# A second buffer for the fronts' high and low parts, and unread full passes of TensorE ahead of the relative attention

## Chip, core and metric

The kernel runs on one core of a Trainium2 chip. The metric is the device time of one execution in microseconds (us).

## What is computed

Two transformer layers over x of 2 batches x 1024 tokens x 128 features, 16 heads of 8 features. Reference, cut:

```python
x = x + _L0_attn_ref(_layernorm(x, axis=-1), L0_attn_Wqkv, L0_attn_Wo)      # rotary attention
x = x + _L0_ffn_ref(_layernorm(x, axis=-1), ...)                            # shared + 7 routed experts
x = x + _L1_attn_ref(_layernorm(x, axis=-1), ...)                           # plain attention with biases
x = x + _L1_ffn_ref(_layernorm(x, axis=-1), ...)                            # relative attention, then 32 experts
...
bd = bd_full[:, :, jnp.arange(Ss)[:, None], rel]
att = jax.nn.softmax((ac + bd) * scale, axis=-1)
```

## The kernel before, in words

Every engine runs its own hand-written program; semaphores tie them together. Ten stages follow each other: front 0, attention 0, front 1, experts 0, front 2, attention 1, front 3, the relative attention, front 4, experts 1. All engines meet only after stages 3, 4, 9 and 10; elsewhere one stage runs into the next.

**A front** takes the 2048 tokens in four groups g of 512 (g // 2 is the batch, g % 2 the half of its 1024 tokens). Fronts 0, 2 and 3 make queries, keys and values for the attention that follows. For one group: VectorE (DVE) normalises the rows (`layernorm`, in which ScalarE makes a square root), TensorE (PE) transposes them (L524), ScalarE (ACT) copies the result to `xTs` (L1333, L1336), and PE multiplies with `w_qkv`: keys and queries (L564), then values (L567). Front 0 adds the rotation on DVE (L1008 to L1018). Then keys and queries are split in a high and a low part, which together carry more bits than one rounded number does. ACT writes the high part to the tile `hl` (keys L1297, L1305, L1307; queries L1300, L1311, L1314), POOL (front 0) or DVE (fronts 2 and 3, L1034 to L1042) subtracts and writes the low part to `hl`. SyncE (SP) then issues three DMAs `q_stack<-hl` (L323) and three `k_stack<-hl` (L333) to the two stacks in device memory. `hl` exists once: before ACT writes the high part of group g it waits on `stk_out` and `stq_out` until all stores of the groups before have landed. What stands behind that wait in ACT's order: the copy of the values (L1318, front 2 has it on DVE), the next `xTs`, the next square root. DVE's order in a front is rows of g+1, then `project` of g.

SP's order in a front: stores of groups 0 and 1; then a wait for both to have landed, the load of head 0 (L359: four DMAs from either stack, and L364 for the relative attention), stores of group 2, the loads of heads 1 and 2, stores of group 3. SP leaves the front when the last store has landed.

**An attention** starts on PE when `products_read` sees the queries, keys and values of all four groups (`qin_ok`, `kin_ok`, `v_ok`). In attentions 0 and 1, PE makes 16 score tiles of 128 queries x 1024 keys for heads 0 and 1 (L589, two matmuls on 32 rows of the array each, which run side by side), DVE takes the row maximum of each (L1118), and the positions (one head each) follow.

**The relative attention** (from L633 on) has more in front of its first position. `prep` makes four products a head, one after the other in bank 7: PE multiplies (L678), DVE multiplies with a table (L1134), after two of them POOL adds (L1609), ACT takes the high part (L1406), POOL the low one (L1611). First come the four products of head 0. Then, for heads n = 0 and 1 and both halves of their queries: two products of head n+1, then four tiles. A tile is `stack_scores` (L687, two matmuls on 32 rows side by side) and `scores` (L695, two matmuls on all 128 rows), then DVE's row maximum (L1139). After 16 tiles the first position starts at L704. Its scores wait on the maximum of the last tile. `Eh` and `El` are the high and low part of a table of 128 x 1024, made by POOL in front 3 (`table_split`).

`PR` (4 x 1024 numbers a partition) holds exponentials in the attentions; in front 0 its third row holds a key input, in front 3 its fourth the table, at the start of front 2 its first half is the experts' sum.

Of the kernel before, what the change touches and what calls it, by code (L numbers as in the profile page):

```python
# [24 lines left out]
P = 128  # L25
# [11 lines left out]
TERMS = 3  # L37
# [50 lines left out]
def two_layers(nc, A, out):  # L88
    with ExitStack() as ctx:
# [16 lines left out]
        def bank(b, dt=F32):  # L106
# [55 lines left out]
        kin = [qk[:, 1, :], PR[:, 2, 0:GW]]  # L162
        hl = sb("hl", [P, 2, 2, GW], F32R)
        rs = sb("rs", [P, NB, P])
# [53 lines left out]
            sem, "atn_ok wo_ok var_ok sd_ok xn_ok xT_ok xs_ok xs_used".split())  # L218
        proj_ok, split_k, stq_out, stk_out, v_ok, xres = map(
            sem, "proj_ok split_k stq_out stk_out v_ok xres".split())  # L220
        qin_ok = sem("qin_ok")
# [74 lines left out]
        def _(e):  # L296
# [17 lines left out]
            def q_out(a, g):  # L314

                b, half = g // 2, g % 2
                if a == 0:
                    e.wait_ge(split_q, g + 1)
                else:
                    e.wait_ge(qin_ok, 4 * a + g + 1)  # L320
                d = q_stack[b * H:(b + 1) * H, :, half * GW:(half + 1) * GW]
                for c in range(TERMS):
                    e.dma_start(d[:, c * DH:(c + 1) * DH, :], hl[:, 0, Q_PARTS[c], :].bitcast(F32)).then_inc(stq_out, 16)  # L323

            def k_out(a, g):
                b, half = g // 2, g % 2
                if a == 0:
                    e.wait_ge(split_k, g + 1)
                else:
                    e.wait_ge(kin_ok, 4 * a + g + 1)  # L330
                d = k_stack[b * H:(b + 1) * H, :, half * GW:(half + 1) * GW]
                for c in range(TERMS):
                    e.dma_start(d[:, c * DH:(c + 1) * DH, :], hl[:, 1, K_PARTS[c], :].bitcast(F32)).then_inc(stk_out, 16)  # L333

# [112 lines left out]
            def front(f):  # L447
# [17 lines left out]
                for g in range(NG):  # L465
                    if k is not None and g < 2:
                        attention_in(k, 1, g)
                    if f not in QKV:
                        continue
                    a = QKV.index(f)  # L470
                    if g == 2:

                        e.wait_ge(stq_out, 16 * TERMS * (4 * a + 2))
                        e.wait_ge(stk_out, 16 * TERMS * (4 * a + 2))
                        e.wait_ge(pad_in, 16 * 3)
                        if f == 3:
# [12 lines left out]
                if f in QKV:  # L489
                    e.wait_ge(stq_out, 16 * 12 * (QKV.index(f) + 1))  # L490
                    e.wait_ge(stk_out, 16 * 12 * (QKV.index(f) + 1))

# [20 lines left out]
        def _(e):  # L513
# [153 lines left out]
            def relative_attention():  # L667
# [62 lines left out]
                def position(n, block, s, first=False, ahead=True, prepare=True, rows_next=True):  # L730
# [5 lines left out]
                    for kt in range(QT):  # L736
# [13 lines left out]
                        if kt == 1 and rows_next:  # L750
                            max_row(n + 1, (s + 1) % SLOTS, 4 * (n + 3) if prepare else 4 * NH)

                products_read(12)
                e.wait_ge(table_split, 1)
                for p in range(4):
                    prep(0, 0, p, 0)
                for n in range(2):
                    for half in range(2):
# [155 lines left out]
        def _(e):  # L914
# [82 lines left out]
            def project(f, a2, g):  # L997
# [31 lines left out]
                if f > 0:  # L1029

                    e.wait_ge(khi_ok, 4 * a2 + g + 1)
                    hi, lo = hl[:, 1, 0, :].bitcast(F32), hl[:, 1, 1, :]
                    if f == 2:
# [3 lines left out]
                    e.wait_ge(qhi_ok, 4 * a2 + g + 1)  # L1037
                    hi, lo = hl[:, 0, 0, :].bitcast(F32), hl[:, 0, 1, :]
                    if f == 2:
# [240 lines left out]
        def _(e):  # L1280
# [3 lines left out]
            def front(f):  # L1284
                a2 = {0: 0, 2: 1, 3: 2}.get(f)

                def projected(g):
# [5 lines left out]
                    if f == 0:  # L1293

                        e.wait_ge(kin_ok, g + 1)
                        e.wait_ge(stk_out, 16 * TERMS * g)
                        e.activation(hl[:, 1, 0, :], kin[half], ACT.Copy).then_inc(khi_ok, 1)  # L1297
                        e.wait_ge(qin_ok, g + 1)
                        e.wait_ge(stq_out, 16 * TERMS * g)
                        e.activation(hl[:, 0, 0, :], qk[:, 0, :], ACT.Copy).then_inc(qhi_ok, 1)  # L1300
                    else:
                        e.wait_ge(proj_ok, pr + 1)
                        e.wait_ge(stk_out, 16 * TERMS * (4 * a2 + g))
                        if f == 2:
                            e.activation(hl[:, 1, 0, :], bank(3), ACT.Identity, bias=cols[:, 3:4]).then_inc(khi_ok, 1)  # L1305
                        else:
                            e.activation(hl[:, 1, 0, :], bank(3), ACT.Copy).then_inc(khi_ok, 1)  # L1307
                        e.wait_ge(proj_ok, pr + 2)
                        e.wait_ge(stq_out, 16 * TERMS * (4 * a2 + g))
                        if f == 2:  # L1310
                            e.activation(hl[:, 0, 0, :], bank(1), ACT.Identity, bias=cols[:, 2:3]).then_inc(qhi_ok, 1)  # L1311
                        else:

                            e.activation(hl[:, 0, 0, :], bank(1), ACT.Copy, scale=SCALE).then_inc(qhi_ok, 1)  # L1314
                    if f != 2:
# [31 lines left out]
                if f in (1, 4):  # L1347
# [3 lines left out]
                    e.wait_ge(gt_ok_a, 2 * (f // 4) + 2)  # L1351

            def attention(a):
                HB = NH * a
# [35 lines left out]
            def relative_attention():  # L1390
# [142 lines left out]
        def _(e):  # L1533
# [13 lines left out]
            def front(f):  # L1547
# [19 lines left out]
                for g in range(NG):  # L1567
                    residual(g + 1)
                    if f == 0:
                        e.wait_ge(khi_ok, g + 1)  # L1570
                        e.tensor_tensor(hl[:, 1, 1, :], kin[g % 2], hl[:, 1, 0, :].bitcast(F32), ALU.subtract)\
                            .then_inc(split_k, 1)
                        e.wait_ge(qhi_ok, g + 1)
                        e.tensor_tensor(hl[:, 0, 1, :], qk[:, 0, :], hl[:, 0, 0, :].bitcast(F32), ALU.subtract)\
                            .then_inc(split_q, 1)
# [184 lines left out]
```

## Time and profile before

| what | before |
|---|---|
| median of 3 runs | 2219.94 us (2218.64 to 2224.51) |
| the profiled execution's own time | 2220.77 us |
| its span in the profile | 2218.8 us |
| granted TensorE clock, mean | 0.937 |
| busy: PE, DVE, ACT, POOL | 2042.4, 1410.8, 1190.7, 518.4 us |

Times in the rows are microseconds from the start of the span. Some 2 us of the execution lie around the span. PEclk is the TensorE clock granted in a stretch, as a share: 1.00 is the level of 2.4 GHz, 0.50 that of 1.2 GHz. A busy PE is one with a matmul in its pipeline, at either level. A line of the timeline gives the start, the busy time of the merged instructions, engine, line, operation, and in brackets how long the engine was idle before it and what ended that.

### The profile page before, as it was taken

The numbers are of one execution on the slowest core, as the hardware profiler recorded it, in microseconds if no ns is written. First come the engines' busy times: TensorE is split into PE (matmuls) and PEld (weight loads), VectorE is DVE, ScalarE is ACT, GpSimd is POOL, SyncE is SP. The second block draws the span as 40 slices with busy tenths as digits, with TensorE's granted clock in tenths as the row PEclk, the third lists the DMA queues.
The fourth block names the chain that finished last, engine by engine and source line by source line (L and its number), as shares of the span: only waits on it lengthen the run. The fifth ranks groups of instructions, "written<-read, shape, count | busy, mean of one in ns | idle before, by whom it ended". The sixth has DMA issues, their size and how long they took to land.

```text
span 2218.8 us, 42827 instructions
## 1 busy us (share of the span) xinstructions
PE 2042.4 (92%) x13696; PEld 1148.4 (52%) x13696; DVE 1410.8 (64%) x1857; ACT 1190.7 (54%) x2289; POOL 518.4 (23%) x497
## 2 busy tenths in 40 slices
PE   4999999599995999999579999999999999986998
PEld 2344444367772344443335555555555555544887
DVE  5899998556657999996654444444444444425777
ACT  1588888356651788888214444444444444432554
POOL 2000000268872000000121122222112222002664
PEclk8799999699996899999759999999999999986999
DMA  7445443222105444442531111112111111013564
GB/s 254 126 108 125 111 121 80 66 91 79 48 0 170 107 110 122 114 119 73 159 90 45 46 44 44 44 45 61 48 44 44 44 44 49 23 52 119 217 219 145
DMA packets 94607, 202.48 MB, mean 91 GB/s; under 512 B 20368, under 2 KB 53648, under 8 KB 89104
## 3 DMA queue, kind: packets, MB, share of 16 engines
q1 hardware_dynamic: 94544, 201.69, 32.0%
q8 instruction: 33, 0.54, 0.1%
q14 instruction: 30, 0.25, 0.0%
HBM read 166.62 MB, written 36.57 MB: 92 GB/s over the span
## 4 chain that ended last, share of the span: by engine, by line
PE 46%; DVE 2%; SPq 1%; issue 1%; DMA 1%; POOL 0%; ACT 0%; DVEq 0%; POOLq 0%; ACTq 0%
PE PS L710 16%; PE PS L695 8%; PE PS L785 8%; PE PS L720 6%; PE PS L704 5%; PE PS L678 2%; PE PS L687 0%; SPq L359 0%; DMA k_stack<-hl 0%; PE PS L728 0%; DMA rope<-r_dram 0%; PE PS L524 0%; DVE rt L1134 0%; PE PS L545 0%; SPq L323 0%
## 5 line engine op out<-in xcount | busy, mean ns | idle before, releaser
L1118 DVE TENSOR_REDUCE M<-PS 128x1 f32<-128x1024 f32 x512 | 598.9, 1220 | 59.1 <-PE PS L589 58.8
L1377 ACT ACTIVATE PR<-PS 128x512 f32<-128x512 f32 x1024 | 535.2, 589 | 111.6 <-PE PS L609 110.5
L1139 DVE TENSOR_REDUCE M<-PS 128x1 f32<-128x1024 f32 x256 | 313.4, 1224 | 421.3 <-PE PS L695 421.3
L1414 ACT ACTIVATE PR<-PS 128x512 f32<-128x512 f32 x512 | 305.1, 597 | 458.4 <-PE PS L710 451.7
L609 PE MATMUL PS<-Qs_r,Ks_r 32*128 32x512 f32 x1024 | 378.1, 503 | 1.2 <-ACT PR L1377 0.9
L619 PE MATMUL PS<-PR,Va 128*32 128x256 f32 x4096 | 317.3, 394 | 0.0
L589 PE MATMUL PS<-Ks_r,Qs_r 32*128 32x512 f32 x1024 | 268.2, 519 | 22.4 <-DVE M L1118 11.0
L589 PEld LDWEIGHTS PS<-Ks_r,Qs_r 32*128 32x128 f32 x1024 | 99.6, 191 | 201.9 <-issue 133.7
L609 PEld LDWEIGHTS PS<-Qs_r,Ks_r 32*128 32x128 f32 x1024 | 152.9, 184 | 89.9 <-ACT PR L1377 64.7
L1545 POOL TENSOR_TENSOR Va<-Vt,nil 128x64 f32<-128x64 f32 x96 | 27.8, 293 | 734.4 <-PE PS L619 601.8
L1609 POOL TENSOR_TENSOR qk<-rt 128x512 f32<-128x512 f32 x64 | 82.0, 1282 | 363.4 <-DVE rt L1134 363.4
L720 PE MATMUL PS<-PR,Va 128*32 128x256 f32 x2048 | 163.6, 391 | 0.1
L710 PE MATMUL PS<-BIG_r,Eh 128*128 128x512 f32 x512 | 159.3, 393 | 0.0
L619 PEld LDWEIGHTS PS<-PR,Va 128*32 128x32 f32 x4096 | 88.1, 109 | 122.5 <-ACT PR L1377 62.9
L1635 POOL TENSOR_TENSOR BIG_r<-BIG,BIG_r 128x512 fp32r<-128x512 f32 (+1 forms) x96 | 129.1, 1353 | 33.7 <-ACT BIG_r L1443 33.4
L687 PE MATMUL PS<-Ks_r,Qs_r 32*128 32x512 f32 x512 | 132.7, 513 | 0.0
L704 PE MATMUL PS<-Qs_r,Ks_r 32*128 32x512 f32 x512 | 128.4, 498 | 1.3 <-DVE M L1139 1.3
L1196 DVE TENSOR_TENSOR BIG<-PS,SRC 128x512 f32<-128x512 f32 (+1 forms) x96 | 66.0, 688 | 81.1 <-PE PS L785 78.4
L785 PE MATMUL PS<-BIG_r,PR_r 128*128 128x512 f32 x384 | 109.6, 395 | 3.1 <-POOL BIG_r L1673 3.1
L785 PE MATMUL PS<-Ah,PR_r 128*128 128x512 f32 x352 | 109.9, 394 | 0.0
L710 PEld LDWEIGHTS PS<-BIG_r,Eh 128*128 128x128 f32 x512 | 96.2, 188 | 21.4
L695 PE MATMUL PS<-Eh,Ah 128*128 128x512 f32 x256 | 102.0, 483 | 0.0
(174 smaller groups left out, 3011.2 us busy)
## 6 DMA issues: line engine op xcount, KB each, us to landing
Qs_r<-q_stack SPq DMA_DIRECT2D x384, 128.0 KB, 2.7
Ks_r<-k_stack SPq DMA_DIRECT2D x384, 128.0 KB, 3.1
Qs<-g_dram SPq DMA_DIRECT2D x30, 1024.0 KB, 4.8
o_dram<-Ob SPq DMA_DIRECT2D x96, 128.0 KB, 2.6
Ks<-g_dram SPq DMA_DIRECT2D x10, 1024.0 KB, 4.9
q_stack<-hl SPq DMA_DIRECT2D x36, 256.0 KB, 3.3
k_stack<-hl SPq DMA_DIRECT2D x36, 256.0 KB, 3.9
Ks<-in_kv SPq DMA_DIRECT2D x32, 128.0 KB, 2.0
```

Of the source, the lines that this page charges most:

```text
L589: m = e.matmul(bank(2 + 2 * (qt % 2) + kh), Qs_r[rows_, s, qt * P:(qt + 1) * P], Ks_r[rows_, s, kh * GW:(kh + 1) * GW], start=True, stop=True)
L609: e.matmul(bank(RING[(x if x < 4 else x + 1) % 3]), Ks_r[rows_, s, kt * P:(kt + 1) * P], Qs_r[rows_, s, qh * GW:(qh + 1) * GW], start=True ...
L619: m = e.matmul(PS[32 * g:32 * g + VC, 6, 0:256], Va[:, s, kt, :], PR[:, kt % 4, g * 256:(g + 1) * 256], start=(kt == 0), stop=(kt == QT - 1))
L695: m = e.matmul(bank(bk + kh), Ahs[s][:, qt * P:(qt + 1) * P], Eh[:, kh * GW:(kh + 1) * GW], start=False, stop=True)
L704: e.matmul(bank(TURN[kt % 2][qh]), Ks_r[rows_, s, kt * P:(kt + 1) * P], Qs_r[rows_, s, qh * GW:(qh + 1) * GW], start=True, stop=False)
L710: m = e.matmul(bank(TURN[kt % 2][qh]), e_part[:, kt * P:(kt + 1) * P], a_part[s][:, qh * GW:(qh + 1) * GW], start=False, stop=(k == 2))
L720: m = e.matmul(PS[32 * g:32 * g + VC, 6, 0:256], Va[:, s, kt, :], PR[:, kt % 4, g * 256:(g + 1) * 256], start=(kt == 0), stop=(kt == QT - 1))
L785: m = e.matmul(out, w[a], h[b], start=start and n == 0, stop=n == 2 or not start, skip_group_check=not start)
L1118: e.tensor_reduce(M[:, s, qt:qt + 1], PS[:, 2 + 2 * (qt % 2):4 + 2 * (qt % 2), :] .rearrange("p a b -> p (a b)"), AX.X, ALU.max, negate=Tr ...
L1139: e.tensor_reduce(M[:, s, qt:qt + 1], PS[:, bk:bk + 2, :].rearrange("p a b -> p (a b)"), AX.X, ALU.max, negate=True).then_inc(max_done, 1)
L1377: e.activation(PR[:, kt % 4, qh * GW:(qh + 1) * GW], bank(RING[(x if x < 4 else x + 1) % 3]), ACT.Exp, scale=SCALE).then_inc(exp_done, 1)
L1414: e.activation(PR[:, kt % 4, qh * GW:(qh + 1) * GW], bank(TURN[kt % 2][qh]), ACT.Exp)\
```

## The change

Two things are changed.

First, `hl` becomes a list of two: `hls[0]` is the old tile, `hls[1]` the first half of `PR` under its rounded type. Groups 0 and 2 of a front use the one, 1 and 3 the other. The semaphores `stq_out` and `stk_out` become a pair each, so ACT waits ahead of group g only for the stores of group g-2. In return, the attentions wait for all stores ahead of ACT's first use of `PR` (`stacks_stored`).

Second, PE makes matmuls whose result nobody reads, on all 128 rows, 512 columns, into bank 6, which is free then (`warm(k)`): 16 once `Eh` is split and ahead of `products_read(12)`, 3 after each of head 0's four products, 1 after each of the 16 tiles.

```diff
-        hl = sb("hl", [P, 2, 2, GW], F32R)
+        hls = [sb("hl", [P, 2, 2, GW], F32R), PR_r[:, 0:2, :].rearrange("p a (b t) -> p a b t", b=2)]
...
             def q_out(a, g):
...
-                    e.dma_start(d[:, c * DH:(c + 1) * DH, :], hl[:, 0, Q_PARTS[c], :].bitcast(F32)).then_inc(stq_out, 16)
+                    e.dma_start(d[:, c * DH:(c + 1) * DH, :], hls[g % 2][:, 0, Q_PARTS[c], :].bitcast(F32))\
+                        .then_inc(stq_out[half], 16)
...
                     if g == 2:
-                        e.wait_ge(stq_out, 16 * TERMS * (4 * a + 2))
-                        e.wait_ge(stk_out, 16 * TERMS * (4 * a + 2))
+                        for half in range(2):
+                            e.wait_ge(stq_out[half], 16 * TERMS * (2 * a + 1))
+                            e.wait_ge(stk_out[half], 16 * TERMS * (2 * a + 1))
...
+                def warm(k):
+
+                    for _ in range(k):
+                        e.matmul(bank(6), Eh[:, 0:P], Eh[:, 0:GW], start=True, stop=True)
+
+                e.wait_ge(table_split, 1)
+                warm(16)
                 products_read(12)
-                e.wait_ge(table_split, 1)
                 for p in range(4):
                     prep(0, 0, p, 0)
+                    warm(3)
...
                         for qt in range(4 * half, 4 * half + 4):
                             stack_scores(n, n, qt, FIRST[(QT * n + qt) % 3])
                             scores(n, n, qt, FIRST[(QT * n + qt) % 3])
+                            warm(1)
...
                         e.wait_ge(proj_ok, pr + 1)
-                        e.wait_ge(stk_out, 16 * TERMS * (4 * a2 + g))
+                        e.wait_ge(stk_out[half], 16 * TERMS * (2 * a2 + g // 2))
...
+            def stacks_stored(a):
+
+                for half in range(2):
+                    e.wait_ge(stq_out[half], 16 * TERMS * 2 * (a + 1))
+                    e.wait_ge(stk_out[half], 16 * TERMS * 2 * (a + 1))
...
                 e.wait_ge(c_in, 16 * N_CONST)
+                stacks_stored(a)
                 max_copy(0, 0)
...
                         high(n, n, h)
+                stacks_stored(2)
                 high(2, 2, 0)
```

PE's order where front 3 ends and the relative attention begins, before (L567 makes the values of the last group, L678 the products, L687 and L695 a tile):

```order
L564 MATMUL PS<-xTs,w_qkv 128x512 x2
L567 MATMUL PS<-w_qkv,xTs 128x128 x4
L678 MATMUL PS<-Qs_r,Ws_r 128x512 x6
L687 MATMUL PS<-Ks_r,Qs_r 128x512 x2
L695 MATMUL PS<-Eh,Ah 128x512 x2
```

The same place in the changed kernel, whose lines stand five further on (L683 is L678, L692 is L687, L700 is L695; L761 is the unread pass; the rows of the four products, alike, are shown twice):

```order
L569 MATMUL PS<-xTs,w_qkv 128x512 x2
L572 MATMUL PS<-w_qkv,xTs 128x128 x4
L761 MATMUL PS<-Eh 128x512 x16
L683 MATMUL PS<-Qs_r,Ws_r 128x512
L761 MATMUL PS<-Eh 128x512 x3
L683 MATMUL PS<-Qs_r,Ws_r 128x512
L761 MATMUL PS<-Eh 128x512 x3
...
L683 MATMUL PS<-Qs_r,Ws_r 128x512 x2
L692 MATMUL PS<-Ks_r,Qs_r 128x512 x2
L700 MATMUL PS<-Eh,Ah 128x512 x2
L761 MATMUL PS<-Eh 128x512
```

16 passes stand between the last values and the first product, 3 behind each of the first four products, and one behind each tile; head 1's and head 2's products have none of their own.

## Rows read from the trace of the kernel before

**Rows 1.** Instructions that read or write hl: what ended their engines' idle time.

```profile
  DMA k_stack<-hl: 52.1, 9
```

**Rows 2.** Timeline of front 0, groups 1 to 3, and attention 0's first matmul.

```profile
24.47 0.69 DVE L1018 TENSOR_TENSOR qk<-rt 128x512 f32<-128x512 f32 x1
...
29.49 0.63 ACT L1297 ACTIVATE hl<-PR 128x512 fp32r<-128x512 f32 x1 [9.93 <-DMA k_stack<-hl]
...
31.66 6.60 PE L564 MATMUL PS<-xTs,w_qkv 128*128 128x512 f32 x8 [7.66 <-ACT xTs L1333]
...
42.28 3.70 PE L564 MATMUL PS<-xTs,w_qkv 128*128 128x512 f32 x8 [2.69 <-ACT xTs L1333]
...
47.77 0.69 DVE L1018 TENSOR_TENSOR qk<-rt 128x512 f32<-128x512 f32 x1
...
51.93 0.61 ACT L1300 ACTIVATE hl<-qk 128x512 fp32r<-128x512 f32 x1
...
53.24 1.22 PE L589 MATMUL PS<-Ks_r,Qs_r 32*128 32x512 f32 x4 [6.36 <-DVEq L1114]
```

**Rows 3.** Timeline of front 2, group 3, and attention 1's first matmul.

```profile
705.95 0.88 DVE L1023 TENSOR_TENSOR Vt<-PS,rows 128x128 f32<-128x128 f32 x4 [5.67 <-PE PS L567]
...
708.72 0.69 ACT L1305 ACTIVATE hl<-PS,cols 128x512 fp32r<-128x512 f32 x1 [8.87 <-DMA k_stack<-hl]
...
710.90 1.22 PE L589 MATMUL PS<-Ks_r,Qs_r 32*128 32x512 f32 x4 [5.07 <-DVE hl L1040]
```

**Rows 4.** Timeline of front 3, group 3, and the relative attention's first product.

```profile
1104.05 1.91 PE L567 MATMUL PS<-w_qkv,xTs 128*128 128x128 f32 x8
...
1110.68 0.60 ACT L1307 ACTIVATE hl<-PS 128x512 fp32r<-128x512 f32 x1 [10.26 <-DMA k_stack<-hl]
...
1112.00 0.42 SPq L364 DMA_DIRECT2D Ws_r<-w_stack  x1
...
1112.73 0.79 PE L678 MATMUL PS<-Qs_r,Ws_r 32*128 32x512 f32 x1 [6.77 <-DVE hl L1042]
```

**Rows 5.** Windows: us, busy of PE, PEld, DVE, ACT, POOL (x), PEclk, DMA share, GB/s.

```profile
1100.00:1105.00 5.00, 4.53 (x9) 2.46 (x10) 0.10 (x1) 0.42 (x1) 0.00 (x0) 0.50 0.73 185
...
1106.00:1109.00 3.00, 0.00 (x0) 0.00 (x0) 0.00 (x0) 0.00 (x0) 0.00 (x0) 1.00 0.94 302
...
1112.00:1160.00 48.00, 37.07 (x82) 15.14 (x82) 28.28 (x30) 5.59 (x9) 16.21 (x16) 0.50 0.32 88
...
1164.00:1166.00 2.00, 2.00 (x11) 1.42 (x11) 0.67 (x1) 0.60 (x1) 0.00 (x0) 1.00 0.00 0
```

**Rows 6.** Timeline, start of the relative attention: products, tiles, first position.

```profile
1113.72 0.69 DVE L1134 TENSOR_TENSOR rt<-PS,rel 128x512 f32<-128x512 f32 x1 [1.05 <-PE PS L678]
...
1117.49 0.69 DVE L1134 TENSOR_TENSOR rt<-PS,rel 128x512 f32<-128x512 f32 x1 [1.51 <-POOL qk L1609]
...
1122.67 1.22 PE L695 MATMUL PS<-Eh,Ah 128*128 128x512 f32 x2
...
1123.83 0.79 PE L687 MATMUL PS<-Ks_r,Qs_r 32*128 32x512 f32 x2
1123.93 1.23 DVE L1139 TENSOR_REDUCE M<-PS 128x1 f32<-128x1024 f32 x1 [0.47 <-PE PS L695]
...
1124.55 1.22 PE L695 MATMUL PS<-Eh,Ah 128*128 128x512 f32 x2
...
1159.80 0.79 PE L704 MATMUL PS<-Qs_r,Ks_r 32*128 32x512 f32 x2 [1.32 <-DVE M L1139]
```

**Rows 7.** Timeline of PE in a position of the relative attention, clock 1.00.

```profile
1180.81 0.49 PE L687 MATMUL PS<-Ks_r,Qs_r 32*128 32x512 f32 x2
1181.23 0.74 PE L695 MATMUL PS<-Eh,BIG_r 128*128 128x512 f32 x2
...
1181.81 0.40 PE L710 MATMUL PS<-Ah,El 128*128 128x512 f32 x1
1182.05 0.40 PE L710 MATMUL PS<-Al,Eh 128*128 128x512 f32 x1
```

More of the change, by code:

```diff
@@ L218, in two_layers @@
             sem, "atn_ok wo_ok var_ok sd_ok xn_ok xT_ok xs_ok xs_used".split())
-        proj_ok, split_k, stq_out, stk_out, v_ok, xres = map(
-            sem, "proj_ok split_k stq_out stk_out v_ok xres".split())
+        proj_ok, split_k, v_ok, xres = map(sem, "proj_ok split_k v_ok xres".split())
+        stq_out = [sem(f"stq_out{s}") for s in range(2)]
+        stk_out = [sem(f"stk_out{s}") for s in range(2)]
         qin_ok = sem("qin_ok")
@@ L332, in k_out @@
                 for c in range(TERMS):
-                    e.dma_start(d[:, c * DH:(c + 1) * DH, :], hl[:, 1, K_PARTS[c], :].bitcast(F32)).then_inc(stk_out, 16)
+                    e.dma_start(d[:, c * DH:(c + 1) * DH, :], hls[g % 2][:, 1, K_PARTS[c], :].bitcast(F32))\
+                        .then_inc(stk_out[half], 16)
             def sums_in(k, b):
@@ L489, in front @@
                 if f in QKV:
-                    e.wait_ge(stq_out, 16 * 12 * (QKV.index(f) + 1))
-                    e.wait_ge(stk_out, 16 * 12 * (QKV.index(f) + 1))
+                    for half in range(2):
+                        e.wait_ge(stq_out[half], 16 * TERMS * 2 * (QKV.index(f) + 1))
+                        e.wait_ge(stk_out[half], 16 * TERMS * 2 * (QKV.index(f) + 1))
             def attention1():
@@ L1031, in project @@
                     e.wait_ge(khi_ok, 4 * a2 + g + 1)
-                    hi, lo = hl[:, 1, 0, :].bitcast(F32), hl[:, 1, 1, :]
+                    hi, lo = hls[g % 2][:, 1, 0, :].bitcast(F32), hls[g % 2][:, 1, 1, :]
                     if f == 2:
@@ L1037, in project @@
                     e.wait_ge(qhi_ok, 4 * a2 + g + 1)
-                    hi, lo = hl[:, 0, 0, :].bitcast(F32), hl[:, 0, 1, :]
+                    hi, lo = hls[g % 2][:, 0, 0, :].bitcast(F32), hls[g % 2][:, 0, 1, :]
                     if f == 2:
@@ L1295, in projected @@
                         e.wait_ge(kin_ok, g + 1)
-                        e.wait_ge(stk_out, 16 * TERMS * g)
-                        e.activation(hl[:, 1, 0, :], kin[half], ACT.Copy).then_inc(khi_ok, 1)
+                        e.wait_ge(stk_out[half], 16 * TERMS * (g // 2))
+                        e.activation(hls[g % 2][:, 1, 0, :], kin[half], ACT.Copy).then_inc(khi_ok, 1)
                         e.wait_ge(qin_ok, g + 1)
-                        e.wait_ge(stq_out, 16 * TERMS * g)
-                        e.activation(hl[:, 0, 0, :], qk[:, 0, :], ACT.Copy).then_inc(qhi_ok, 1)
+                        e.wait_ge(stq_out[half], 16 * TERMS * (g // 2))
+                        e.activation(hls[g % 2][:, 0, 0, :], qk[:, 0, :], ACT.Copy).then_inc(qhi_ok, 1)
                     else:
                         e.wait_ge(proj_ok, pr + 1)
-                        e.wait_ge(stk_out, 16 * TERMS * (4 * a2 + g))
+                        e.wait_ge(stk_out[half], 16 * TERMS * (2 * a2 + g // 2))
                         if f == 2:
-                            e.activation(hl[:, 1, 0, :], bank(3), ACT.Identity, bias=cols[:, 3:4]).then_inc(khi_ok, 1)
+                            e.activation(hls[g % 2][:, 1, 0, :], bank(3), ACT.Identity, bias=cols[:, 3:4]).then_inc(khi_ok, 1)
                         else:
-                            e.activation(hl[:, 1, 0, :], bank(3), ACT.Copy).then_inc(khi_ok, 1)
+                            e.activation(hls[g % 2][:, 1, 0, :], bank(3), ACT.Copy).then_inc(khi_ok, 1)
                         e.wait_ge(proj_ok, pr + 2)
-                        e.wait_ge(stq_out, 16 * TERMS * (4 * a2 + g))
+                        e.wait_ge(stq_out[half], 16 * TERMS * (2 * a2 + g // 2))
                         if f == 2:
-                            e.activation(hl[:, 0, 0, :], bank(1), ACT.Identity, bias=cols[:, 2:3]).then_inc(qhi_ok, 1)
+                            e.activation(hls[g % 2][:, 0, 0, :], bank(1), ACT.Identity, bias=cols[:, 2:3]).then_inc(qhi_ok, 1)
                         else:
-                            e.activation(hl[:, 0, 0, :], bank(1), ACT.Copy, scale=SCALE).then_inc(qhi_ok, 1)
+                            e.activation(hls[g % 2][:, 0, 0, :], bank(1), ACT.Copy, scale=SCALE).then_inc(qhi_ok, 1)
                     if f != 2:
@@ L1351, in front @@
                     e.wait_ge(gt_ok_a, 2 * (f // 4) + 2)
+            def stacks_stored(a):
+                for half in range(2):
+                    e.wait_ge(stq_out[half], 16 * TERMS * 2 * (a + 1))
+                    e.wait_ge(stk_out[half], 16 * TERMS * 2 * (a + 1))
             def attention(a):
@@ L1570, in front @@
                         e.wait_ge(khi_ok, g + 1)
-                        e.tensor_tensor(hl[:, 1, 1, :], kin[g % 2], hl[:, 1, 0, :].bitcast(F32), ALU.subtract)\
+                        e.tensor_tensor(hls[g % 2][:, 1, 1, :], kin[g % 2], hls[g % 2][:, 1, 0, :].bitcast(F32), ALU.subtract)\
                             .then_inc(split_k, 1)
                         e.wait_ge(qhi_ok, g + 1)
-                        e.tensor_tensor(hl[:, 0, 1, :], qk[:, 0, :], hl[:, 0, 0, :].bitcast(F32), ALU.subtract)\
+                        e.tensor_tensor(hls[g % 2][:, 0, 1, :], qk[:, 0, :], hls[g % 2][:, 0, 0, :].bitcast(F32), ALU.subtract)\
                             .then_inc(split_q, 1)
```

## The prediction

> **What bounds the kernel now.** I read the list of waits on the tile `hl` first, then the timelines of the three fronts that write it, then the windows around the relative attention, whose PEclk column tells where TensorE ran at 1.2 GHz. The positions of the three attentions and the experts keep PE busy all the time and lose nothing that this change touches. It touches two kinds of gaps.
>
> The first are store waits. Engines stood idle before an access to `hl` 52.1 us in 9 cases until a store to `k_stack` had landed [rows 1]. Not all of that is on the path. In front 0 it is: ACT stands still 9.93 us until 29.49, and PE's projections of group 2 (L564), at 31.66, wait for the `xTs` behind it on ACT [rows 2]. In the middle of fronts 2 and 3 it is not: there PE waits for DVE, which is busy with two layer norms a group. At the end of all three it is again, since nothing but the last split stands between PE and the attention [rows 2 to 4].
>
> The second is the clock. From 1112 to 1160 PE has the low level throughout (0.50) though it is busy 37.07 of 48 us; in the first position it rises, and 1164 to 1166 shows 1.00 [rows 5]. This stretch is a chain PE, DVE, PE, so its length depends on PE's speed. What decides it otherwise is DVE's row maximum, 1.23 us a tile [rows 6]; a tile of PE lasts 1.88 (L695 at 1122.67 to the next at 1124.55). So PE, not DVE, sets the tiles' pace, and only at the low clock.
>
> **The sum.** All terms are set against the profiled execution of 2220.77 us, 0.83 above the median of the runs.
>
> *Front 0: 9.6 us less.* Group 1's query is ready when L1018 ends, 24.47 + 0.69 = 25.16. With the second buffer ACT then writes the high part (0.61), copies the values and `xTs` (1.31 lie between the start of the high part and PE's first matmul after the value copy, 51.93 to 53.24; `xTs` adds 0.6), so L564 of group 2 starts near 27.0 instead of 31.66: 4.7. In group 2 the wait covers almost nothing, because keys and queries come as late as the landing: 0.3 for its query. Group 3's query is ready at 47.77 + 0.69 = 48.46, and ACT took it at 51.93: 3.4 [rows 2]. Its buffer was left by group 1, whose stores are issued some 5 us earlier, so they have landed by then. Sum 8.4. The clock adds to it: group 2's eight matmuls took 6.60 us after 7.66 us of idle PE, group 3's the same work in 3.70 after 2.69 us of idle [rows 2]. With 2.9 us of idle ahead of it group 2 looks like group 3, which would take some 2.5 from its chain; it is close enough to a fall that I take half, 1.2. The bounds are 5.9 (group 3 falls to the low clock instead) and 10.9 (both high). Nothing is late next: head 0 is loaded ahead of the stores of group 2, as soon as group 1 has landed, which also comes earlier; heads 1 and 2 are needed eight and sixteen tiles later.
>
> *Front 2: 2.6 less.* Group 3's values are on DVE at 705.95 for 0.88, whatever `hl` does. Then come the two low parts, 0.66 from start to start and 0.74 for the last, ready at about 708.2; before, ACT's high part came at 708.72 and PE started at 710.90 [rows 3]. PE now starts at 708.3. SP's issues do not move (they are back to back), so the row of maxima of head 0, which goes out after the last store has landed, gains less; it is needed only 16 tiles after the start. ACT's new wait for all stores stands ahead of the first copy of maxima, and the stores land before that copy is due, or with it.
>
> *Front 3: 2.8 less.* PE's last value matmuls run from 1104.05 for 1.91, to 1105.96; ACT's value copy would end about 0.7 later, at 1106.7, where the first product could start, against 1112.73 [rows 4]. That is 6.0. But 16 unread passes stand ahead of it. A pass costs 0.43 at the low clock (two take 1.22, one alone 0.79 [rows 4, 6]) and 0.24 at the high one (1181.81 to 1182.05 [rows 7]). PE is busy from before 1101 to 1105.96, and in 1106 to 1109 the clock is 1.00 [rows 5]: it had risen just as the work ended. The passes hence run at the high level and end near 1105.96 + 16 x 0.24 + 0.1 = 1109.9. Bounds: all low 1113.1 (0.4 lost), or wholly hidden 6.0 gained. Head 1's products need a load whose last issue stays at 1112.00 to 1112.42 [rows 4]; head 1's first product now comes near 1116, so the load has 3.6 us to land in before it becomes a wait.
>
> *Products of head 0: 1.5 less.* From the first product to the first row maximum it takes 1123.93 - 1112.73 = 11.2 us. Four times on that path DVE waits for a product, whose latency is 0.79 low and 0.40 high [rows 6, 7]: 4 x 0.39. The three passes behind each end before DVE has freed the bank (two products take 3.77 us, 1113.72 to 1117.49 [rows 6], passes and products at the high clock 2 x 1.3), so they cost nothing.
>
> *Tiles: 7.8 less.* At the high clock the pair on 32 rows takes 0.42 to the next pass, two passes 0.58 [rows 7], the unread one 0.24. For the way back to the pair, which no row shows at that clock, the bounds are 0.24 (nothing exposed) and 0.42 (as the way there; at the low clock both ways cost 0.72: 1123.83 to 1124.55, and 1.16 less 0.43 [rows 6]); I take 0.42. A tile is then 1.42 (two passes 0.58 less the 0.24 counted once more when the next is a pass: 0.42 + 0.34 + 0.24 + 0.42). DVE's bound is 1.23. Twelve of the 16 steps from tile to tile lie inside a half: 12 x (1.88 - 1.42) = 5.5. In the steps between halves one path through a pair and two passes is shortened by 0.30 + 0.48: with three steps 2.1 to 2.3, taken as 2.1; the transposed maxima 0.2. The unread pass costs 0.24 of each inner step; behind a half's last tile DVE covers it. If it were hidden and DVE set the pace, 12 x 0.19 = 2.3 more would go.
>
> *First position: 1.8 less.* It runs low for its first 4.3 us now; at the high clock that piece takes 2.5 (the sequence of [rows 7]).
>
> Sum: 9.6 + 2.6 + 2.8 + 1.5 + 7.8 + 1.8 = 26.1. 2220.8 - 26.1 = **2194.7 us**.
>
> **Does the clock hold?** All of the last three terms rest on it. For: PE has work in every microsecond or two from 1106 on, and in front 0 it kept the high level through 2.69 us of nothing [rows 2]; the longest gaps now are about 1.3 us. Against: the row of 1112 to 1160 shows PE busy 77% of the time and never promoted [rows 5]; keeping a level could be as demanding as reaching it. The Trainium skill, page "TensorE: Matmul & The Clock Gate", section "A second HAM failure mode: psum-queue depth-cycling", tells of a kernel whose PE paused shortly between groups of matmuls, bank after bank, and whose clock went back and forth. By that rule the next case is what comes. No row of this kernel shows a fall while PE was working at such a density; they show falls after it stood still, so I give it the smaller chance.
>
> **Rivals.**
>
> *B. The clock falls among head 0's products and stays low through the tiles.* Then three passes a product are on the path (2.3 a product, 4.6 instead of 3.77 for two: 1.7 in all) and 12 passes of 0.43 in the tiles (5.2); front 3's 2.8 stays, the first position gains nothing. 9.6 + 2.6 + 2.8 - 6.9 = 8.1: 2212.7. Chance 0.12.
>
> *C. The second buffer only moves the wait,* from the landing of stores to the loads of heads on SP's queue, which hold half of each front's end. For: SP's issues are back to back there. Against: head 0's load is issued ahead of group 2's stores. The fronts 0 and 2 give nothing, the passes still 11: 2209.8. Chance 0.04.
>
> *D. The 16 passes never run high.* They end at 1113.1, then as in B: 12.2 - 0.4 - 6.9 = 4.9 less, 2215.9, no change within what can be told. Chance 0.04.
>
> *E, slower.* As D, but the unread passes do not overlap each other and take 0.79 apiece, as a lone one does: place, the 40 passes that lie on the path at the low clock. Their cost is 40p - 9.8 with p for one (7.4 at 0.43, 21.8 at 0.79), against 12.2 gained in the fronts: 2230.4. It decides from p = 0.72, where it exceeds the gain by the 0.3%, some 6.7 us, that a measurement of this kernel can tell from no change. Against it: L695's pair overlaps [rows 6]. Chance 0.04.
>
> That the passes are dropped as unread, or the waits not split, can be excluded: the order of instructions shows them.
>
> **How the numbers follow.** The forecast's case has 0.76. Its own range is 2189 to 2200: below, both clocks of front 0 high (1.3), DVE setting the tiles' pace (2.3) and two microseconds of spread between executions; above, front 0 at its lower bound (3.7) and up to 1.5 for the phase at which the clock rises in attentions 0 and 1. Taking in B, C and a little spread the range is 2188.5 to 2213, which leaves D, E and tails of the others out, under 2 in 10. Faster by over 0.3% (below 2213.3): forecast, C and most of B, 0.90. Within: D and the rest of B, 0.06. Slower: 0.04.
>
> **What the profile after would show.** Right: no idle of ACT before the high part of group 1 in front 0; attention 0's first matmul near 43.6, attention 1's 12 us earlier than now and 2.6 sooner after its front's start; PEclk 1.00 from the passes to the first position; reduces every 1.4 us; first product to L709 (now L704) in about 37.8 us instead of 47.1. Wrong: PEclk of 0.50 among products or tiles; reduces 2.3 us apart (B) or 1.23 apart (passes hidden); a new wait of L564 or of the first matmul on a load; ACT waiting ahead of its first copy of maxima long enough to reach the first position.

## The result and the profile after

The changed kernel's median is 2213.55 us (19 runs, 2203.11 to 2224.23), against 2220.82 us (19 runs, 2217.26 to 2233.11) before: the ratio is 0.9956, 95% interval 0.9942 to 0.9971. It is faster by 0.44%. The forecast of 2194.7 us was 18.9 us too low, and its range ends 0.6 us below the measured median. The profiled execution took 2214.52 us, with a span of 2212.4 us and a mean clock of 0.936.

The fronts first. These rows answer to [rows 2 to 4]; L569 is the projection that was L564, L594 the first score matmul (was L589), L683 the first product (was L678), L761 an unread pass.

```profile
23.21 0.63 ACT L1310 ACTIVATE PR_r<-PR 128x512 fp32r<-128x512 f32 x1 [3.59 <-DVE PR L1024]
...
27.42 5.40 PE L569 MATMUL PS<-xTs,w_qkv 128*128 128x512 f32 x8 [3.35 <-ACT xTs L1346]
...
37.50 5.40 PE L569 MATMUL PS<-xTs,w_qkv 128*128 128x512 f32 x8 [3.35 <-ACT xTs L1346]
...
47.16 0.73 PE L594 MATMUL PS<-Ks_r,Qs_r 32*128 32x512 f32 x4 [3.37 <-DVEq L1127]
...
702.54 0.73 PE L594 MATMUL PS<-Ks_r,Qs_r 32*128 32x512 f32 x4 [2.36 <-DVE PR_r L1053]
...
1102.22 4.12 PE L761 MATMUL PS<-Eh 128*128 128x512 f32 x16
...
1106.27 0.49 PE L683 MATMUL PS<-Qs_r,Ws_r 32*128 32x512 f32 x1
```

No store ends a wait of ACT ahead of a high part any more: its high part of group 1 waits for DVE. The new wait for all stores, ahead of ACT's first copy of maxima, does take time (12.3 us of idle in attention 0, 16.6 in attention 1, to 715.96), but it does not reach the path: the first position follows the first score matmul after 17.8 us, before after 18.0. Attention 0 starts 6.1 us earlier, attention 1 8.4 and the first product 6.5. Between these points the change gains 3.1 us in front 2 (from the front's first transpose to the first score matmul 39.4 us before, 36.3 now) and 3.3 in front 3 (43.3 before, 40.0 now). The gain on arrival is no larger because something that the forecast did not contain took 4.4 us in each of attentions 0 and 1. (Experts 0 then took 2.4 us less, 252.1 us from front 1's first transpose to those of the experts' sum, 254.4 before. The other executions lie between 252.1 and 256.0, so this is spread, and without it attention 1 would start some 6 us earlier, not 8.4.) Here is the last head of attention 0, in windows of the kernel before and of the changed kernel:

```profile
385.00:401.00 16.00, 15.60 (x152) 6.18 (x141) 0.69 (x1) 13.43 (x27) 0.00 (x0) 1.00 0.25 75
```

```profile
386.00:398.00 12.00, 11.87 (x76) 3.94 (x75) 1.39 (x2) 6.45 (x13) 0.00 (x0) 0.50 0.33 100
...
1041.00:1053.00 12.00, 11.92 (x76) 3.79 (x75) 1.39 (x2) 6.72 (x14) 0.00 (x0) 0.51 0.32 100
```

Before, the last head and most of the one ahead of it lie in the 16 us, at clock 1.00; after, the last head runs at 0.50, in attention 0 and again in attention 1. From copy to copy of the output the last head took 7.93 and 7.92 us before, 12.30 and 12.29 after.

Now the start of the relative attention, which answers to [rows 5, 6]:

```profile
1104.00:1112.00 8.00, 7.13 (x26) 4.11 (x25) 2.34 (x4) 0.63 (x1) 2.18 (x2) 1.00 1.00 260
1112.00:1113.00 1.00, 1.00 (x4) 0.33 (x2) 0.42 (x1) 0.00 (x0) 0.87 (x2) 1.00 1.09 254
1113.00:1114.00 1.00, 0.04 (x1) 0.00 (x0) 0.13 (x1) 0.20 (x1) 0.76 (x1) 1.00 1.06 250
1114.00:1116.00 2.00, 1.39 (x8) 0.73 (x8) 1.41 (x3) 0.43 (x1) 1.50 (x3) 1.00 0.99 290
1116.00:1117.00 1.00, 1.00 (x5) 0.66 (x5) 1.00 (x1) 0.00 (x0) 1.00 (x2) 0.67 1.03 381
1117.00:1156.00 39.00, 36.14 (x81) 16.88 (x79) 22.01 (x22) 4.07 (x6) 9.96 (x11) 0.50 0.17 49
```

```profile
1106.96 0.69 DVE L1147 TENSOR_TENSOR rt<-PS,rel 128x512 f32<-128x512 f32 x1 [4.75 <-PE PS L683]
...
1112.57 0.47 PE L683 MATMUL PS<-Qs_r,Ws_r 32*128 32x512 f32 x1
...
1114.61 0.50 PE L683 MATMUL PS<-Qs_r,Ws_r 32*128 32x512 f32 x1 [1.58 <-DVE rt L1147]
...
1117.64 1.23 DVE L1152 TENSOR_REDUCE M<-PS 128x1 f32<-128x1024 f32 x1 [0.59 <-PE PS L700]
...
1119.94 1.23 DVE L1152 TENSOR_REDUCE M<-PS 128x1 f32<-128x1024 f32 x1 [1.07 <-PE PS L700]
...
1156.38 0.79 PE L709 MATMUL PS<-Qs_r,Ks_r 32*128 32x512 f32 x2 [0.89 <-DVE M L1152]
```

The clock rises during the first of the 16 passes, so 15 of them run high (0.23 us from one to the next), and so do all four products of head 0 and the first tile. Then, one tile in, the clock falls (0.67 in 1116 to 1117) and stays low up to the first position. Ahead of the fall stands the thinnest place: between the two products of head 1, 1112.57 and 1114.61, PE has 1.58 us without work. The next longest pause from the first product to the fall is 0.81, ahead of head 0's fourth product. From the fall on each tile also carries its unread pass, and the row maxima come 2.30 us apart instead of 1.88. First product to first position takes 50.1 us, 3.0 more than before, where the forecast said 37.8.

### The profile page after: what moved, and what is told of

Same layout as the page of the kernel before. It is cut to its first block, busy times and chain, and to the rows that moved or that the text cites. A ratio compares the mean times of both kernels' runs of the same rounds, so it can differ in the third digit from the quotient of the medians.

```text
span 2212.4 us, 42927 instructions
## 1 busy us (share of the span) xinstructions
PE 2063.7 (93%) x13740; PEld 1159.3 (52%) x13740; DVE 1411.6 (64%) x1857; ACT 1193.2 (54%) x2289; POOL 518.3 (23%) x497
## 4 chain that ended last, share of the span: by engine, by line
PE 47%; DVE 2%; DMA 1%; SPq 0%; issue 0%; ACT 0%; POOL 0%; DVEq 0%; ACTq 0%; POOLq 0%
PE PS L715 16%; PE PS L700 8%; PE PS L798 8%; PE PS L725 7%; PE PS L709 5%; PE PS L683 2%; PE PS L692 0%; PE PS L761 0%; DMA Ks<-in_kv 0%; PE PS L733 0%; PE PS L529 0%; DVE rt L1147 0%; DMA rope<-r_dram 0%; PE PS L550 0%; DVE st L939 0%
## 5 line engine op out<-in xcount | busy, mean ns | idle before, releaser
L624 PE MATMUL PS<-PR,Va 128*32 128x256 f32 x4096 | 323.5, 401 | 0.0
L594 PE MATMUL PS<-Ks_r,Qs_r 32*128 32x512 f32 x1024 | 266.3, 517 | 17.1 <-DVE M L1131 11.4
L594 PEld LDWEIGHTS PS<-Ks_r,Qs_r 32*128 32x128 f32 x1024 | 98.7, 189 | 195.8 <-issue 122.7
L725 PE MATMUL PS<-PR,Va 128*32 128x256 f32 x2048 | 163.6, 391 | 0.1
L692 PE MATMUL PS<-Ks_r,Qs_r 32*128 32x512 f32 x512 | 132.1, 511 | 0.0
L715 PE MATMUL PS<-BIG_r,El 128*128 128x512 f32 x256 | 101.8, 398 | 0.0
## 6 DMA issues: line engine op xcount, KB each, us to landing
q_stack<-hl SPq DMA_DIRECT2D x18, 256.0 KB, 3.1
k_stack<-hl SPq DMA_DIRECT2D x18, 256.0 KB, 3.9
q_stack<-PR_r SPq DMA_DIRECT2D x18, 256.0 KB, 3.6
```

The lines of the kernel that those rows point to most:

```text
L594: m = e.matmul(bank(2 + 2 * (qt % 2) + kh), Qs_r[rows_, s, qt * P:(qt + 1) * P], Ks_r[rows_, s, kh * GW:(kh + 1) * GW], start=True, stop=True)
L624: m = e.matmul(PS[32 * g:32 * g + VC, 6, 0:256], Va[:, s, kt, :], PR[:, kt % 4, g * 256:(g + 1) * 256], start=(kt == 0), stop=(kt == QT - 1))
L715: m = e.matmul(bank(TURN[kt % 2][qh]), e_part[:, kt * P:(kt + 1) * P], a_part[s][:, qh * GW:(qh + 1) * GW], start=False, stop=(k == 2))
L725: m = e.matmul(PS[32 * g:32 * g + VC, 6, 0:256], Va[:, s, kt, :], PR[:, kt % 4, g * 256:(g + 1) * 256], start=(kt == 0), stop=(kt == QT - 1))
```

## The experiments

Edits are against the changed kernel unless it is said otherwise. The kernel before was measured beside e1, e2, e3 and e5 (2222.58 us, 18 runs), again beside e4, e6, e7 and e8 (2223.40, 20 runs), and beside e9, e10, r1 and r2 (2223.32, 17 runs). A ratio is to the kernel before as measured beside it. "The stretch" is the time from the first product of the relative attention to its first position.

**e1_buffer: the second buffer alone.**

```diff
-                warm(16)
...
-                    warm(3)
...
-                            warm(1)
```

> The second buffer alone, no unread passes. Theory (the buffer gives its gain in the fronts, the passes took some of it back): attention 0 starts 6 us earlier than in the kernel before, front 2 gives 2.6 to 3.1, front 3 up to 6 (first product of the relative attention near the end of its values plus 0.7), the tiles stay at 1.88 us a step at the low clock. Sum 12 to 15 us, so 2206 to 2209. Rival (the loads of heads are what ends the fronts): less than 8 us. The length of the last head of attentions 0 and 1 is 7.9 us where the clock holds and 12.3 where it falls, whatever the kernel.

Measured: 2211.27 us (7 runs), ratio 0.9954 [0.9937, 0.9970]. Attention 0 starts at 47.12 us and attention 1 at 700.51; first product to first position takes 47.4 us, as before. The buffer alone gives the whole gain of the change (0.9954 against 0.9956). The time misses the expected 2206 to 2209 us by 2 us.

**e2_passes: the passes alone.** The edit is against the kernel before: the diff of the change without the lines on `hls`, `stq_out` and `stk_out`:

```diff
-        hls = [sb("hl", [P, 2, 2, GW], F32R), PR_r[:, 0:2, :].rearrange("p a (b t) -> p a b t", b=2)]
+        hl = sb("hl", [P, 2, 2, GW], F32R)
```

> The unread passes alone, one buffer. The 16 passes stand where PE idled, so the first product is at most 0.5 us later than before; the clock is up or falls as in the changed kernel. Theory: it falls among the products of head 0 or 1, tiles then take 2.30 us a step, and the kernel is 4 to 6 us slower than before, 2224 to 2227. Rival (the clock held in most executions, and the profiled one was bad luck): tiles at 1.3, 10 us faster than before.

Measured: 2226.68 us (12 runs), ratio 1.0011 [0.9993, 1.0029]: no change that can be told. With one buffer the 16 passes run while the last high parts still wait for the stores, and PE then stands still:

```profile
1112.93 3.90 PE L756 MATMUL PS<-Eh 128*128 128x512 f32 x16
1120.08 0.79 PE L678 MATMUL PS<-Qs_r,Ws_r 32*128 32x512 f32 x1 [3.25 <-DVE hl L1050]
```

The first product already runs at the low level (0.79), and with the unread passes 52.9 us go by to the first position.

**e3_gap: three more passes in the thin places,** behind the first of each two products of heads 1 and 2: four places, twelve passes.

```diff
                             prep(n + 1, n + 1, p, 0)
+                            if p % 2 == 0:
+                                warm(3)
```

> The changed kernel with three more passes after the first of each two products of heads 1 and 2, where none stand and PE idled 1.6 to 2 us before the clock fell. Theory (it fell because of that gap in the passes): PEclk 1.00 from the 16 passes to the first position, tiles 1.3 us a step, first product to first position about 37 us instead of 50, the kernel 11 to 13 us faster than the changed one, 2201. Rival (the tiles themselves, at one pass each, do not hold it): it falls some tiles later and they go on at 2.30, gain under 4 us.

Measured: 2195.68 us (6 runs), ratio 0.9876 [0.9856, 0.9896]. One window covers everything from ahead of the first product to the first position, and the tiles follow each other every 1.32 us:

```profile
1104.00:1144.00 40.00, 36.26 (x140) 19.01 (x138) 27.74 (x29) 5.82 (x9) 16.34 (x16) 1.00 0.54 150
```

```profile
1117.41 0.50 PE L692 MATMUL PS<-Ks_r,Qs_r 32*128 32x512 f32 x2
...
1118.73 0.50 PE L692 MATMUL PS<-Ks_r,Qs_r 32*128 32x512 f32 x2
...
1120.05 0.50 PE L692 MATMUL PS<-Ks_r,Qs_r 32*128 32x512 f32 x2
```

The pause between head 1's products is 0.70 us instead of 1.58, and the stretch takes 36.3 us instead of 50.1. This is the case that the forecast described (37.8), reached by an edit of two lines. Only just behind it, at 1144.5, does this execution's clock fall, after 1.09 us of wait for the last maximum; it is back at 1147.9.

**e5_no_tile: no pass behind the tiles.**

```diff
-                            warm(1)
```

> The changed kernel without the pass behind each tile; 16 and 3 stay. Theory (at the low clock the passes of the tiles are pure cost, 12 on the path at 0.43): if the clock falls as before, steps of 1.88 instead of 2.30, 5 us faster than the changed kernel, 2208. Rival (they cost nothing since DVE sets the pace): steps stay above 2.2.

Measured: 2208.65 us (4 runs), ratio 0.9939 [0.9916, 0.9962]. The clock falls at 1112.8, among head 1's products, and the row maxima are 1.88 us apart again; the stretch takes 46.1 us against 50.1. So at the low level the tiles' passes cost 0.42 a tile. Whether they hold a level can't be read here, since the fall comes ahead of the first tile; e4 tells.

**e4_gap_no_tile: both edits, the passes of e3 and none behind the tiles.**

> As the kernel with the gaps filled, but no pass behind a tile: 16, 3 after each product of head 0 and after every other one of heads 1 and 2. Theory (a tile's own three slots of matmul a step hold the level once it is reached, the gap was what lost it): PEclk stays 1.00, steps at DVE's 1.13 to 1.2, first product to first position 34 to 36 us. Rival (the pass behind each tile is what holds it): the clock falls among the tiles, steps of 1.88, over 40 us.

Measured: 2194.49 us (5 runs), ratio 0.9877 [0.9857, 0.9897].

```profile
1106.13 0.47 PE L683 MATMUL PS<-Qs_r,Ws_r 32*128 32x512 f32 x1 [0.38 <-DMA Ws_r<-w_stack]
1106.53 0.99 PE L761 MATMUL PS<-Eh 128*128 128x512 f32 x3
...
1107.78 0.49 PE L683 MATMUL PS<-Qs_r,Ws_r 32*128 32x512 f32 x1 [0.26 <-DVE rt L1148]
...
1108.88 0.50 PE L692 MATMUL PS<-Ks_r,Qs_r 32*128 32x512 f32 x2
...
1108.99 4.62 DVE L1153 TENSOR_REDUCE M<-PS 128x1 f32<-128x1024 f32 x4
...
1109.97 0.50 PE L692 MATMUL PS<-Ks_r,Qs_r 32*128 32x512 f32 x2
...
1133.32 0.49 PE L709 MATMUL PS<-Qs_r,Ks_r 32*128 32x512 f32 x2 [1.43 <-DVE M L1153]
```

```profile
1095.00:1140.00 45.00, 39.88 (x165) 20.62 (x164) 29.65 (x31) 9.10 (x15) 16.30 (x16) 1.00 0.52 142
```

The level holds with no unread work in the tiles at all, and even through the 1.43 us without work ahead of the first position. PE's step inside a half is then 1.09 us, shorter than DVE's maximum; four maxima run back to back in 4.62 (1.16 each, where a lone one takes 1.23), and DVE sets the pace. The stretch takes 33.9 us. The profiled execution is 2.4 us quicker there than that of e3, a difference that the medians (1.2 us) can't tell. With e3 it is the fastest version of the study: 1.2% below the kernel before, and some 0.8% below the changed kernel (0.9877 / 0.9956).

**e8_no16: as e3, without the 16 passes.**

```diff
-                warm(16)
...
+                            if p % 2 == 0:
+                                warm(3)
```

> As the kernel with the gaps filled, without the 16 passes. The first product starts up to 3 us earlier, right behind the values. Theory (the 16 are what carries the high level over, since front 3's own matmuls may or may not have raised it): in part of the executions the products and tiles run low, median 3 to 8 us above the kernel with the 16. Rival (front 3's matmuls and the three passes suffice): as fast or up to 3 us faster, 2193 to 2196.

Measured: 2209.21 us (9 runs), ratio 0.9941 [0.9920, 0.9962].

```profile
1111.99 0.47 PE L683 MATMUL PS<-Qs_r,Ws_r 32*128 32x512 f32 x1 [1.71 <-DMA Ws_r<-w_stack]
```

Head 0's products run high without the 16. But PE then reaches head 1's first product before its load has landed, pauses 1.71 us, and the clock falls at about 1114.0. It is back by 1131, so the stretch takes 44.0.

**e9_eight: as e4, with 8 passes for the 16.**

> The kernel with the gaps filled and no tile passes, with 8 passes instead of 16 in front. Theory (front 3's last matmuls and 8 passes make one dense stretch long enough to be at the high level, and 8 are enough to bridge until the products are ready): the first product starts up to 2 us earlier than with 16, the level holds, 2192 to 2195. Rival (the long dense stretch is needed): in part of the executions low through the products, median 4 to 10 us above 2194.5.

Measured: 2210.90 us (6 runs), ratio 0.9940 [0.9921, 0.9959].

```profile
1108.07 0.67 PE L683 MATMUL PS<-Qs_r,Ws_r 32*128 32x512 f32 x1 [1.15 <-DMA Ws_r<-w_stack]
```

```profile
1107.00:1108.00 1.00, 0.00 (x0) 0.00 (x0) 0.00 (x0) 0.00 (x0) 1.00 (x1) 1.00 0.97 213
1108.00:1110.00 2.00, 1.93 (x4) 1.02 (x4) 0.69 (x1) 0.63 (x1) 1.26 (x2) 0.54 1.05 238
1110.00:1148.00 38.00, 37.75 (x83) 16.03 (x82) 23.14 (x23) 4.07 (x6) 11.27 (x13) 0.50 0.25 75
```

With eight passes the first product comes 1.0 us sooner after front 3's first transpose than in e4 (37.97 against 38.93). But the wait for the same load, 1.15 us, costs the level for all 16 tiles, and the stretch takes 48.5 us instead of 33.9. The 16 passes are also a delay that lets head 1's load land in time.

**e10_gap_one_buffer: the passes of e4 with one buffer** (the kernel before with the 16 and 3 passes and those of e3).

> The kernel before with 16 and 3 passes and the gaps filled, no tile passes, one buffer. Theory (buffer and clock add): the clock holds as with two buffers, first product to first position 34 us instead of 47, 11 to 13 us and 2 for the first head gained, 2208 to 2211. Rival (the clock holds only because the second buffer brings front and passes together without a pause): the first product behind a pause of PE, low among the tiles, over 2216.

Measured: 2223.22 us (12 runs), ratio 0.9998 [0.9985, 1.0012].

```profile
1111.33 0.79 PE L678 MATMUL PS<-Qs_r,Ws_r 32*128 32x512 f32 x1 [3.05 <-DVE hl L1051]
```

```profile
1108.00:1111.00 3.00, 0.29 (x2) 0.00 (x0) 1.01 (x2) 1.57 (x3) 0.00 (x0) 1.00 1.00 266
1111.00:1112.00 1.00, 0.67 (x1) 0.28 (x1) 0.28 (x1) 0.00 (x0) 0.00 (x0) 0.55 1.00 233
1112.00:1160.00 48.00, 48.00 (x102) 21.32 (x101) 26.39 (x27) 5.33 (x8) 16.25 (x16) 0.50 0.29 80
```

The buffer alone is worth 0.46%, these passes alone nothing, both together 1.23%. They do not add: placed as here, the passes hold the clock only if the last split follows them at once, which takes the buffer. More passes, to bridge the wait with one buffer, were not tried.

**e6_fill_last: one unread pass a key tile in the last two heads** of attentions 0 and 1, against the loss in the last head.

```diff
+                            for _ in range(fill):
+                                e.matmul(bank(2), Ks_r[:, s, 0:P], Ks_r[:, s, 0:GW], start=True, stop=True)
...
-                    position(NH - SLOTS + s, NH // SLOTS - 1, s, ahead=s < 2, rows_next=s < 3)
+                    position(NH - SLOTS + s, NH // SLOTS - 1, s, ahead=s < 2, rows_next=s < 3, fill=0 if s < 2 else 1)
```

> The changed kernel with one unread full pass (on Ks_r, into bank 2) per key tile in the last two heads of attentions 0 and 1, 16 an attention. Theory (in the profile after, the clock fell in the last head of both, which then took 12.3 us instead of 7.9, by the phase of the clock and not by the change): with the passes it does not fall, the last head takes 7.9 to 9 in both, and the kernel is 2 to 5 us faster than the changed one in the median, since the fall comes only in part of the executions. Rival (it falls all the same, or the passes lengthen both heads by 0.2 a step or more): last head above 12, or no gain.

Measured: 2219.57 us (12 runs), ratio 0.9989 [0.9974, 1.0004], a miss.

```profile
386.00:396.00 10.00, 10.00 (x91) 4.18 (x83) 1.39 (x2) 7.64 (x15) 0.00 (x0) 1.00 0.37 119
```

The level holds, but the last head takes 9.7 us where it took 7.9 at the high level without passes, and the heads before it 2.7 more: 4.4 us an attention, as much as a fall costs (12.3 - 7.9 = 4.4), and now in both attentions, in e6 as in e7.

From front 3 on e6 is the changed kernel, and so a further sample of its fall. The clock falls at 1117.3, behind the same 1.58 us, but it comes back and falls once more among the tiles, behind two pauses of 1.26 us between the next products; the stretch takes 43.8 us:

```profile
1116.00:1121.00 5.00, 4.33 (x13) 2.16 (x13) 3.02 (x4) 1.12 (x2) 3.69 (x4) 0.66 1.01 345
1121.00:1134.00 13.00, 10.48 (x42) 5.06 (x40) 11.18 (x12) 0.63 (x1) 3.63 (x5) 1.00 0.01 4
1134.00:1152.00 18.00, 16.46 (x39) 7.66 (x37) 10.47 (x10) 2.81 (x4) 5.14 (x6) 0.51 0.25 61
```

**e7_gap_fill: e3 and e6 together.**

> Both together: passes after the first of each two products of heads 1 and 2, and passes in the last two heads of attentions 0 and 1. Theory: the gains add, 2190 to 2194. Rival: no better than the passes in the gaps alone, 2196.

Measured: 2205.00 us (6 runs), ratio 0.9916 [0.9898, 0.9934]: 9.3 us above e3, about twice the 4.4, where 2190 to 2194 was expected. The stretch at the start of the relative attention takes 36.3 us, as in e3.

**r1_after and r2_after: the changed kernel twice more,** for the places at which the clock falls.

> The changed kernel once more, one look. Theory (the fall between head 0's last product with passes and the first tile is a weak place that the clock's phase hits in some executions and not in others): fall at another place or none, first product to first position anywhere from 37 to 50 us. Rival (it falls there every time): 50 us again.

> The changed kernel a third time, one look: as the look before. With both, and the kernel with passes in the last heads, four samples of where the clock falls; and four of the last heads of attentions 0 and 1, 7.9 us where it holds and about 12 where it falls.

Measured: 2213.91 and 2215.07 us. In both the clock falls in the first or second tile, at 1114.1 and 1116.7, and the stretch takes 50.8 and 50.4 us. With e6 that makes four executions of this sequence out of four: this fall belongs to the kernel. How long the level then stays low does not (e6). The last heads are another matter. In r1 attention 0's fell (12.3 us) and attention 1's held (7.9), in r2 both fell (11.8 and 12.3). Over all profiled executions without the fill they held in both attentions before, in e1, e2, e9 and e10; one of the two fell in e3 (attention 0), e4, e5 and e8 (attention 1; in e4 only in part, 10.4 us).

## Why the prediction was wrong

Of 26.1 us 6.3 came (2220.77 to 2214.52, one execution each). Step by step:

- **Front 0: forecast 9.6, measured 6.1,** near its lower bound of 5.9. Group 2's projection starts 4.2 us earlier (forecast 4.7) and takes 5.40 instead of 6.60, the half that was assumed. But group 3's takes 5.40 instead of 3.70: in the changed kernel both groups begin high, after 3.35 us of idle, and the clock falls for part of them. This is a mis-sized term, and what was off in it is the clock of group 3.
- **Front 2: forecast 2.6, measured 3.1. Front 3: forecast 2.8, measured 3.3.** Near. The first product starts at 1106.27, 4.05 us after the first pass, since 15 of the 16 ran high; in the other eight executions with two buffers and passes in front the level was up already, by 0.1 to 1.0 us.
- **Products: forecast 1.5, measured 1.65** from the first product to the first row maximum (11.2 us before, 1106.27 to 1115.82 after). The number agrees by luck. Head 0's products gave only 0.87 of it (first product to DVE's first multiplication for head 1: 8.47 us before, 7.60 after), the rest came from head 1's products and the first tile, which the term left out. DVE waits for PE at three of the four products, not at all four: the third wait, at 1117.49, is ended by POOL [rows 6]. And each gives 0.30, since the product's latency at the high level is 0.49, not the 0.40 of a pass on all rows [rows 7]. That the passes are covered was right.
- **Tiles: forecast 7.8 less, measured 4.7 more. First position: forecast 1.8, about nothing.** This is the step that failed, and it is the one under "Does the clock hold?": there PE was said to have work in every microsecond or two, and 1.3 us was taken for the longest gap. The three passes stand behind head 0's products alone, and the two products of head 1 stand bare, with 1.58 us of nothing between them. The step passed over this place because it looked at the products in the sum (head 0's) and at the tiles. e3 puts passes there and behind the later bare products, and nothing else is changed; the level holds to the end of the tiles. e4 shows that the tiles needed nothing. The evidence that was used against a fall, 2.69 us without work in front 0, came from a different place in the program and did not carry over.
- **What the length of a pause tells.** A single pause's length does not decide it: 1.43 us ahead of e4's first position and 1.26 in e6 (1123.94) kept the level, 1.09 in e3 stood just ahead of a fall, and e5 lost it behind 0.93 and 0.78 with little between. What does decide it stays open. Shown is that the level lasted in three executions of three once passes stood behind the bare products and head 1's load was nearly in time.
- **The tile's price, where the clock does hold, was forecast as 1.42 us;** e3 shows 1.32, and its tiles take 9.2 us less than before, where 7.8 was forecast. Without the pass it is 1.09 on PE, under DVE's 1.23.
- **Rival B, chance 0.12, is nearest to what came, and its number by luck.** It put the fall among head 0's products, 2212.7 us; it came one tile past head 1's, and the median is 2213.55. Its 0.43 for a tile's unread pass is right (measured 0.42). But it had 9.6 for front 0 (measured 6.1), 1.7 lost in products (measured 1.65 gained) and nothing for the last heads; these errors happen to cancel.
- **Not in the forecast: the last heads,** 4.4 us each in the profiled execution. r1 and r2 show that they fall in some executions of the same kernel and hold in others, so a median holds part of it. What sets this was not found: in the 12 us ahead of the fall in attention 0 PE was busy 11.87 at clock 1.00 (374 to 386), and the fill of e6 only exchanges it for a fixed cost. In all profiled executions with two buffers and no fill 9 of 18 last heads fell, with one buffer 0 of 6. Whether the second buffer has a part in it, by the time at which it lets each attention end, or whether this is chance, these few executions can't tell; it stays open.
- **The rest of the account.** Of the 8.1 us that the changed kernel was ahead at the first row maximum, 3.4 were left at the first position. The span ends 6.4 ahead, 2.5 of that from 2034 to 2052, where the kernel before shows a clock of 0.81 and the changed one 1.00, a difference that the change has no known part in. Low stretches are also left ahead of attentions 0 and 1, where no passes were tried: in the changed kernel the clock is 0.50 from 48.0 to 75.3 and from 703.3 to 730.6, so that the first ten microseconds of positions run low in both.

The Trainium skill, page "TensorE: Matmul & The Clock Gate", section "A second HAM failure mode: psum-queue depth-cycling", tells of a kernel in which short pauses between groups of matmuls cost the level time and again. The prediction weighed it and gave it the smaller chance. The traces agree in this: of the ten executions with two buffers and unread passes, the seven in which a pause ahead of or between head 1's products was left (1.58 us in the changed kernel, r1, r2 and e6, 1.71 in e8, 1.15 in e9, 0.93 and 0.78 in e5) lost the level right behind it, and the three in which it was filled (e3, e4, e7; 0.70, 0.38 and 0.26, and 0.70 us left) kept it. They differ in what follows: in five of the seven the level did not go back and forth but stayed low up to the first position, in e8 it rose once, and only in e6 did it rise and fall again.

## What to carry to other kernels

Passes meant to hold a clock are undone by one place that they leave out: list PE's gaps one by one over the whole prologue, in the order of instructions, before a term is built on "it holds". Filler ahead of work also shifts that work against its loads: 16 passes were right here and 8 were not, for a load that neither the passes nor the products touch. And where filler is not what keeps the level, it is only cost: 0.23 us a tile at the high level, 0.42 at the low one, and 4.4 us an attention in the last heads.

## What the runs showed of the hardware

- The level was lost although PE was nearly always busy. In the last heads it was busy 11.87 of 12.00 us at 0.50, with matmuls on 32 rows and 32 columns, and in e10 48.00 of 48.00 us at 0.50, full passes among them. A busy share alone does not tell the level.
- It was kept, with PE busy 39.88 of 45.00 us, through the products and tiles of e4. The tiles' sequence is that of the kernel before, where it ran at 0.50 from 1112 to 1160 [rows 5]: the same tiles ran at either level.
- The level can also come back among the tiles: at 1120.7 in e6, and at 1131.1 in e8 after PE had been busy 17.00 of 17.00 us at 0.50. In e10 it did not come back in 48.
- A tile costs 1.88 us low and 1.09 high on PE (1.7 times, not 2); one unread pass in it costs 0.42 low and 0.23 high (1.32 - 1.09).
